# Ungated attention of a four-layer kernel: score matmuls on four 32-row quarters of TensorE, tiles of 512 queries

**Trace summary.** How to read it: one execution, slowest core, us unless ns; L and a number is a source line. 1 busy time by engine, 2 the same in 40 slices (tenths; PEclk the granted TensorE clock), 3 DMA queues, 4 the chain that set the end, 5 groups by cost and what they waited for, 6 DMA issues and landing times. The chain is left out here.

```text
span 2228.7 us, 30830 instructions; the slowest of 8 cores (2201.4 to 2228.7 us)
## 1 busy us (share of the span) xinstructions
PE 1811.7 (81%) x11638; PEld 1003.0 (45%) x11638; DVE 1721.0 (77%) x1312; ACT 1166.9 (52%) x2011; POOL 1278.1 (57%) x631
## 2 busy tenths in 40 slices
PE   7896448887887878878888876688498999899998
PEld 3332134444444544544444442144133333378886
DVE  1798459999999999999999993378355777245666
ACT  3584355756657575665757550400124666645554
POOL 0032249999999999999999991023000211234563
PEclk9898769999999999999999998889699999999999
DMA  2269971734517162442726207587800000000000
GB/s 63 66 210 220 256 206 52 188 98 90 183 41 228 50 202 77 100 174 52 217 57 209 57 11 226 136 151 78 67 0 1 2 2 2 2 1 4 8 8 11
DMA packets 122641, 212.01 MB, mean 95 GB/s; under 512 B 58472, under 2 KB 64736, under 8 KB 122176
## 3 DMA queue, kind: packets, MB, share of 16 engines
q1 hardware_dynamic: 122496, 210.05, 37.0%
HBM read 146.09 MB, written 63.92 MB: 94 GB/s over the span
## 5 line engine op out<-in xcount | busy, mean ns | idle before, releaser
L785 POOL TENSOR_TENSOR b_hid<-b_hid,b_c_row 128x1024 f32<-128x1024 f32 x240 | 568.3, 2377 | 38.2 <-ACT b_carry L842 38.0
L937 PE MATMUL b_p_op<-b_diag_b,b_dtx_t 128*128 128x128 f32 x3072 | 397.8, 283 | 166.3 <-DVE b_hid L898 158.1
L937 PEld LDWEIGHTS b_p_op<-b_diag_b,b_dtx_t 128*128 128x128 f32 x3072 | 363.0, 194 | 329.8 <-DVE b_hid L898 184.4
L775 POOL TENSOR_TENSOR b_inp<-ahead_room,ahead_b_row 128x1024 f32<-128x1024 f32 x192 | 456.5, 2378 | 0.0
L986 PE MATMUL b_p_y<-b_hid,kept_ident 64*64 64x512 f32 x3072 | 371.8, 594 | 1.7 <-DVE b_hid L904 0.9
L898 DVE TENSOR_TENSOR_SCAN b_hid<-b_decay,b_carry,b_p_op 128x1024 f32<-128x1024 f32 x144 | 336.1, 2334 | 4.5 <-PE b_p_op L937 3.0
L898 DVE TENSOR_TENSOR_SCAN b_hid<-b_p_op,b_carry,b_inp 128x1024 f32<-128x1024 f32 x144 | 336.5, 2337 | 0.0
L842 ACT ACTIVATE b_carry<-b_hid 128x1 f32<-128x1 f32 x384 | 76.3, 199 | 319.4 <-DVE b_hid L898 315.6
L1757 DVE TENSOR_REDUCE g_part_max<-g_p_x 128x1 f32<-128x1024 f32 x128 | 153.7, 1216 | 87.2 <-PE g_p_x L1868 87.2
L838 ACT ACTIVATE b_decay<-ahead_room,ahead_a_neg 128x1024 f32<-128x1024 f32 x192 | 217.6, 1133 | 0.0
L838 ACT ACTIVATE b_p_op<-ahead_room,ahead_a_neg 128x1024 f32<-128x1024 f32 x192 | 211.6, 1102 | 0.0
(11 more groups left out here) (233 smaller groups left out, 2609.2 us busy)
## 6 DMA issues: line engine op xcount, KB each, us to landing
b_c_row<-row_scratch SPq DMA_DIRECT2D x80, 512.0 KB, 12.0
ahead_b_row<-row_scratch SPq DMA_DIRECT2D x64, 512.0 KB, 12.2
dt_scratch<-a_dt SPq DMA_DIRECT2D x16, 768.0 KB, 11.2
dtx_scratch<-a_dtx SPq DMA_DIRECT2D x16, 768.0 KB, 10.7
ahead_room<-dt_scratch SPq DMA_DIRECT2D x24, 512.0 KB, 3.8
ahead_room<-dtx_scratch SPq DMA_DIRECT2D x24, 512.0 KB, 3.7
y_scratch<-b_y_sb SPq DMA_DIRECT2D x96, 128.0 KB, 2.5
gate_scratch<-a_gate SPq DMA_DIRECT2D x8, 768.0 KB, 4.5
```

The source lines that it names most:

```text
L775: pool.tensor_tensor(inp[:, turn % NI, :], dtx[:, g % 2, :], b_row[:, i, :], ALU.mult).then_inc(s["input_pool"], 1)
L785: pool.tensor_tensor(h, h, c_row[:, i, :], ALU.mult).then_inc(s["product_pool"], 1)
L937: mm = pe.matmul(p_op[:, u % NS, block_of(b)], dtx_t[:, g % 2, block_of(b)], diag_b[:, k, block_of(b)], start=True, stop=True)
```

**Timings so far.**

- time, median of 3 runs: 2236.11 us (2235.93 to 2237.95)
- profiled execution: 2230.45 us
- its span, slowest core (core 2): 2228.7 us
- spans of the 8 cores: 2201.4 to 2228.7 us
- mean granted TensorE clock, core 2: 0.949
- busy share of the span: PE, DVE, ACT, POOL: 81%, 77%, 52%, 57%
- PE busy from 2000 to 2190 us: 190.0 of 190 us, granted clock 1.00

**Task.**

```python
def _L3_conv_ref(x, Wt, bt, Wd, bd):
    LATENT = 96
    RDK = LATENT ** 0.5
    B, C, H, W = x.shape          # 4, 192, 64, 64 here
    N = H * W
    t = jnp.einsum('bchw,oc->bohw', x, Wt) + bt[None, :, None, None]
    Q, V, K = t[:, :LATENT], t[:, LATENT:2 * LATENT], t[:, 2 * LATENT:]
    Qf, Vf, Kf = (a.reshape(B, LATENT, N) for a in (Q, V, K))
    score = jnp.einsum('bcq,bck->bqk', Qf, Kf) / jnp.asarray(RDK, x.dtype)
    index = jax.nn.softmax(score, axis=1)
    out = jnp.einsum('bcq,bqk->bck', Vf, index).reshape(B, LATENT, H, W)
    out = jnp.einsum('bchw,oc->bohw', out, Wd) + bd[None, :, None, None]
    return out + x
```

**Change tried.** Tiles have 512 queries: a unit is 2 key blocks by 512 queries, 16 units to a tile, 4 tiles, again 64 units of 128 x 1024. Two units are made together. The 96 channels are cut into three parts of 32; the keys lie so that four consecutive key blocks stand in the four quarters of 32 partitions, and a transfer copies each tile's queries to all four quarters. A pair of units then takes 12 matmuls (3 parts, 4 quarters) of 32 rows by 512 columns, and its two PSUM slots are claimed at once and announced full at once. The keys are projected straight into the quarters, 128 columns a matmul. In a pair VectorE takes the maximum of the second unit first, ScalarE copies the first unit meanwhile, and copies the second after its maximum. The exponential runs 17 units behind and the weighing 18; the ring has 20 units, four of them in the room of x. Outputs still leave by 256 queries, and the last four units are weighed in halves. Order of all engines: scores n and n + 1, exponential n - 17, weighing n - 18, exponential n - 16, weighing n - 17.

```diff
--- before.py
+++ after.py
@@ -1517,7 +1517,32 @@
     nc.all_engine_barrier()
 
 
-KEYS_AHEAD = 3
+KEYS_AHEAD = 6
+LANE, LANES_PARTS = 32, 3
+
+
+def lane_rows(i):
+
+    return slice(i * LANE, (i + 1) * LANE)
+
+
+def project_keys(pe, to, w, x, g):
+
+    for part in range(LANES_PARTS):
+        for h in range(2):
+            for lane in range(4):
+                c = (4 * g + lane) * 128
+                mm = pe.matmul(to[lane_rows(lane), part * 128:(part + 1) * 128], w[:, h, lane_rows(part)], x[:, h, c:c + 128],
+                               start=(h == 0), stop=(h == 1), tile_position=(0, lane * LANE))
+    return mm
+
+
+def keys_out(act, ka, source, bias, g):
+
+    for part in range(LANES_PARTS):
+        ins = act.activation(ka[:, part, g, :], source[:, part * 128:(part + 1) * 128], ACT.Identity,
+                             bias=bias[:, part:part + 1])
+    return ins
 
 
 def gated_attention(nc, sem, x, kept, ka, rowmax_d):
...
-                    projected((what, n, 0), ka, kept.h_dim, kept.bias_k[:, 0:1])
+                    bank_filled(act, (what, n, 0))
+                    keys_out(act, ka, bank((what, n, 0)), kept.bias_k, n).then_inc(s["bank_taken"], 1)
                 elif what == "s" and n < LATE:
                     weights_of(n)
                 elif what == "s" and n % 2:
@@ -1954,7 +1980,8 @@
                     project((what, n, 0), wk, 128)
                 elif what == "key":
                     pe.wait_ge(s["out"], n + 1)
-                    project((what, n, 0), kept.h_wk, kept.h_dim)
+                    claim_bank((what, n, 0))
+                    project_keys(pe, bank((what, n, 0)), kept.h_wk, x, n).then_inc(s["bank_filled"], 1)
...
@@ -1983,62 +2010,73 @@
     SCALE = float(D) ** -0.5
     KB = L // 128
     PAIR = 2 * TT
-    TQ = 256
+    TQ = TT
+    PQ = TQ // 2
     NQ = OWN // TQ
     UB = PAIR // TQ
     UT = KB // UB
     UNITS = NQ * UT
     NSLOT = 3
-    RING = 16
+    RING, RING_OWN = 20, 16
     VB = 4
-    QC = TT
-    EXP, WEIGH = 10, 11
+    GROUP = 4
+    EXP, WEIGH = 17, 18
     DVE_TILE = NQ - 1
-
-    KEYS_AT, VALUES_AT, QUERIES_AT = 4, 8, 12
-    plan = [("own", 0), ("q", 0)]
-    fill = {n: [] for n in range(UNITS + WEIGH + 3)}
-    fill[KEYS_AT] += [("k", i) for i in range(KEYS_AHEAD, L // PAIR)]
-    for i in range(KB // VB):
-        fill[VALUES_AT + i].append(("v", i))
-    for i in range(1, OWN // QC):
-        fill[2 * i - 1].append(("own", i))
-        fill[QUERIES_AT * i].append(("q", i))
-    for n in range(UNITS + WEIGH + 3):
+    SPLIT_AT = UNITS - 4
+
+    fill = {n: [] for n in range(UNITS + WEIGH + 1)}
+    fill[0] = [("v", 2)]
+    fill[2] = [("own", 1), ("v", 3)]
+    fill[4] = [("v", 4)]
+    fill[6] = [("own", 2), ("v", 5)]
+    fill[8] = [("own", 3), ("v", 6)]
+    fill[10] = [("v", 7)]
+    fill[12] = [("q", 1)]
+    fill[14] = [("q", 2), ("q", 3)]
+    plan = [("own", 0)] + [("k", KEYS_AHEAD), ("v", 0), ("q", 0), ("v", 1), ("k", KEYS_AHEAD + 1)]
+
+    def weighing(n):
+
+        steps = []
+        if 0 <= n - EXP < UNITS:
+            steps.append(("exp", n - EXP))
+        m = n - WEIGH
+        if 0 <= m < SPLIT_AT:
+            steps.append(("weigh", m))
+            if m % UT == UT - 1:
+                steps.append(("sums", 2 * (m // UT)))
+        for i in range(2):
+            if m >= UT and m % UT == 2 * i:
+                p = 2 * (m // UT - 1) + i
+                steps += [("o", p), ("finish", p)]
+        return steps
+
+    for n in range(SPLIT_AT + WEIGH):
         t, u = n // UT, n % UT
-        if u == 1 and 0 < t <= NQ:
-            plan.append(("row", t - 1))
-        if n < UNITS:
-            plan.append(("s", n))
-        if u == UT - 1 and t < NQ:
-            plan.append(("top", t))
-        if u == 1 and 0 < t <= NQ and n < UNITS:
-            plan.append(("spread", t - 1))
-        if 0 <= n - EXP < UNITS:
-            plan.append(("exp", n - EXP))
-        m = n - WEIGH
-        if 0 <= m < UNITS:
-            plan.append(("weigh", m))
-            if m % UT == UT - 1:
-                plan.append(("sums", m // UT))
+        pair = [("s", n), ("s", n + 1)] if n < UNITS and n % 2 == 0 else []
+        if u == 0 and 1 <= t <= NQ:
+            plan.append(("turn", t - 1))
+            if t == 1:
+                plan += pair + [("spread", 0), ("row", 0)] + weighing(n)
+            else:
+                plan += weighing(n) + [("spread", t - 1), ("row", t - 1)] + pair
+        else:
+            plan += pair
+            if pair and u == UT - 2:
+                plan.append(("top", t))
+            plan += weighing(n)
         plan += fill[n]
-        if u == 0 and 0 < t <= NQ:
-            plan.append(("turn", t - 1))
-        if u == 1 and 0 < t <= NQ and n >= UNITS:
-            plan.append(("spread", t - 1))
-        if m >= UT and m % UT == 0:
-            plan += [("o", m // UT - 1), ("finish", m // UT - 1)]
-
-    EMPTIED_BY = {"k": "copied", "q": "copied", "v": "copied", "s": "max", "o": "normed"}
-    order = [e for e in plan if e[0] in EMPTIED_BY]
+    plan += [("half", (m, 0)) for m in range(SPLIT_AT, UNITS)] + [("sums", 2 * NQ - 2), ("half", (SPLIT_AT, 1))]
+    plan += [("o", 2 * NQ - 2), ("finish", 2 * NQ - 2)] + [("half", (m, 1)) for m in range(SPLIT_AT + 1, UNITS)]
+    plan += [("sums", 2 * NQ - 1), ("o", 2 * NQ - 1), ("finish", 2 * NQ - 1)]
+    exps = [n for what, n in plan if what == "exp"]
+    at_half = plan.index(("half", (SPLIT_AT, 0)))
+    plan = plan[:at_half] + [("exp", n) for n in range(len(exps), UNITS)] + plan[at_half:]
+
+    order = [e for e in plan if e[0] in ("k", "q", "v", "s", "o")]
     at = {key: n for n, key in enumerate(order)}
-    copies = [e for e in order if e[0] in ("k", "q", "v", "s")]
+    copies = [e for e in order if e[0] != "o"]
     copy_at = {key: n + 1 for n, key in enumerate(copies)}
...
-        ring = sb("ring", [128, RING, PAIR])
+        ring = sb("ring", [128, RING_OWN, PAIR])
...
+        x_room = x[:, :, :].rearrange("p h t -> p (h t)")
+        ring_late = x_room[:, 0:(RING - RING_OWN) * PAIR].rearrange("p (i t) -> p i t", t=PAIR)
+        lane_q = [room.rearrange("p (i q) -> p i q", q=TQ) for room in (
+            ahead.room[:, 2 * OWN:2 * OWN + LANES_PARTS * TQ], x_room[:, after_ring + 4 * TQ:after_ring + (4 + LANES_PARTS) * TQ])]
...
+        def maximum_turn(n):
+
+            return n if n % 2 else n + 2
+
+        def kept_scores(n):
+
+            i = n % RING
+            return ring[:, i, :] if i < RING_OWN else ring_late[:, i - RING_OWN, :]
...
+            def queries_to_lanes(t):
+                hold(sp, s["sp_go"], s["copied"], copy_at[("q", t)])
+                if t == 1:
+                    sp.wait_ge(s["picked"], OWN // TQ * SHARE)
+                    x_is_free(sp)
+                    sp.sem_inc(s["sp_go"], 1)
+                if t >= 2:
+                    sp.wait_ge(s["filled"], at[("s", (t - 1) * UT - 1)] + 1)
+                    sp.sem_inc(s["sp_go"], 1)
+                for part in range(LANES_PARTS):
+                    for lane in range(4):
+                        sp.dma_start(lane_q[t % 2][lane_rows(lane), part, :], qa[lane_rows(part), t * TQ:(t + 1) * TQ]
+                                     ).then_inc(s[f"q_lane{t % 2}"], 16)
+
+            for t in range(3):
+                queries_to_lanes(t)
+            for p in range(2 * NQ):
+                if p == 2:
+                    queries_to_lanes(3)
...
             def keep(n):
                 filled(act, ("s", n))
                 freed(act, s["weighed"], n, RING)
-                act.activation(ring[:, n % RING, :], slot(("s", n)), ACT.Copy).then_inc(s["copied"], 1)
+                if n % 2:
+                    act.wait_ge(s["max"], maximum_turn(n))
+                if n == RING_OWN:
+                    x_is_free(act)
+                    act.wait_ge(s["picked"], OWN // TQ * SHARE)
+                act.activation(kept_scores(n), slot(("s", n)), ACT.Copy).then_inc(s["copied"], 1)
...
             def maximum(n):
 
-                dve.wait_ge(s["copied"], copy_at[("s", n)])
-                if n % UT == 0:
-                    reach(dve, s["fold"], n // UT, 2, 0)
+                if n % 2:
+                    filled(dve, ("s", n))
+                else:
+                    dve.wait_ge(s["copied"], copy_at[("s", n)])
+                if n % UT == 1:
+                    reach(dve, s["fold"], n // UT, 1, 0)
                     dve.tensor_copy(peak[:, :], slot(("s", n))).then_inc(s["max"], 1)
                 else:
-                    dve.wait_ge(s["max"], n)
+                    dve.wait_ge(s["max"], maximum_turn(n) - 1)
                     dve.tensor_tensor(peak[:, :], slot(("s", n)), peak[:, :], ALU.max).then_inc(s["max"], 1)
 
             def fold(t):
...
-                elif what == "s":
+                elif what == "s" and n % 2 == 0:
+                    maximum(n + 1)
                     maximum(n)
...
             def scores(n):
```

(140 more changed lines are left out.)

36 lines of the change are left out of this document (18 added, 18 removed).

**Effect.** Run time went up by 1.5%.

Timed beside each other, the changed kernel took 2262.64 us (median of 10 runs) and the kernel before 2227.87 us (10 runs): ratio 1.0152, 95% interval 1.0127 to 1.0178. It is slower by 34.8 us. The profiled execution took 2273.64 us, its slowest core (core 1) 2271.7 us.

What follows compares the result with a forecast made beforehand. TensorE was taken to set the pace, held up by ScalarE's order. From first scores at 1954.6, terms 3, 50, 4, 191, 5, about 10, 28 and 12 end at 2257, 28 us more; 24 were forecast: 2260 us, range 2226 to 2284.

Steps and rivals of the forecast that it cites:

- a pair of units takes 8.3 us instead of 7.0: Middle of the last stage: scores 2.8, ScalarE's way to the exponential 3.4, one weighing 1.75, with hand-overs 8.3 us a pair.
- this stretch of 23 pairs: Pairs with weighing, after the first nine: 23 pairs at 8.3 us, 191 us, then turns and finishing 5.
- quarters make the scores of a pair 0.7 us shorter: Scores on TensorE: about 2.8 us instead of 3.5 a pair, which would save 22 us over 32 pairs.
- 3 us for key pieces and the transfer of queries: Start of the last stage: first scores 3 us later, for key pieces and the transfer of queries.
- the sum's 28 us: Whole kernel: the terms end at 2257 against a span of 2228.7, 28 us more, of which 24 were forecast.
- nine pairs without weighing 50 us, 4 more for projections and turns: First nine pairs: 5.5 us each, as the next waits for two maxima (2.45), 50 us; projections and turns beside them 4.
- 50 us from the last scores to the end: End of the stage: about 10 us until the last tile's first exponential, 16 weighings 28, last outputs 12.
- The strongest rival: Middle pairs: exponentials don't hold TensorE up, a pair lasts 2.8 + 3.5, 46 us come back, 2214 us; faster had 0.16.

**Why the prediction was right, and which term of it was not.**

**Main cause, shown.** The change made the kernel slower by 1.5% (2262.64 against 2227.87 us, 34.8 us) because TensorE, which sets the pace of this stage, now waits for ScalarE's exponentials: 22 times, 34.0 us in all, where it waited 0.4 us before. The new order asks for the exponential of unit n - 17 only one step before its weighing, and on ScalarE that exponential stands behind both copies of a pair of units that becomes full all at once. With the exponential moved one unit ahead (lag 16), the stage fell from 319.6 to 296.7 us; with the weighing moved one unit back (lag 19) instead, to 298.2 us. In both, a pair of units took 6.39 us instead of 8.24. So 23 of the 38 us that the stage had gained in length go with these waits. The other 15 stay: most of them are the later start (first scores 17.3 us after the stage's first matmul, before 6.8).

**Step: a pair of units takes 8.3 us instead of 7.0.** An undisturbed pair took 8.24. The prediction built it from the scores (forecast 2.8 us, measured 2.79), the way through ScalarE to the exponential (forecast 3.4; 3.46 from the start of ScalarE's first copy to the start of the weighing) and one weighing (1.75; 1.86). It came from reading the order in which each in-order engine would meet its work, not from busy shares: those said that ScalarE was idle nearly half of the time, and it still was, 3.98 us ahead of each pair. The prediction gave this stretch of 23 pairs 191 us and 5 for turns and finishing, 196; it took 191.6 in all on core 1, so this term was 4 us too long.

**Step: quarters make the scores of a pair 0.7 us shorter.** Against the kernel before this holds for the scores alone (3.5 us before, by 7.07 for four units; 2.79 after), though the step was not sound: it cited a row in which one instruction starts 0.51 us behind another, and six of those are 3.1 us, not 2.8. That 2.8 came out is luck as far as the cited row goes; the matmuls of one quarter follow each other 0.53 and then 0.43 us apart in the measured pair. For the pair as a whole the size was high. With the exponential one unit ahead, everything else kept, and the scores made by four matmuls of 96 rows instead of twelve of 32, a pair took 6.87 us instead of 6.39, and the stage 16.0 us longer. The scores alone differ by 0.64 us (3.43 to 2.79), but the two weighings between them last 3.60 us beside scores on quarters and 3.44 beside scores on the whole array (3.50 in the kernel before). The Trainium skill, "TensorEngine Tiling (Array Packing)", section Tiling Modes, states that changing the tiling mode drains TensorE; the 0.16 us that the weighings are longer beside quarters agrees with it, but no run isolated the drain. The same page, section Performance Considerations, states that tiling speeds up TensorE but not the emptying of PSUM. This trace agrees: the two copies still take 1.02 us each and the two maxima 2.55 us together, and what hangs on them became the limit.

**Step: 3 us for key pieces and the transfer of queries.** This term was mis-sized: the first scores start 10.5 us later in the stage (17.3 instead of 6.8 us, medians of the cores). The twelve copies of the queries into the four quarters leave one queue over 7.37 us, and TensorE idled 6.53 us for the last; two key pieces and two value projections ahead of the scores are the rest. With half of the transfers issued from ScalarE's queue the wait was 3.29 us. The prediction put 3 us on key pieces and transfer together and did not count how many transfers leave one behind the other. These 7.5 us are the largest of the errors between the sum's 28 us and the stage's 38.

**Step: nine pairs without weighing 50 us, 4 more for projections and turns.** On core 1 they took 56.6 us (1970.07 to 2026.71), against 54. The value projections (2.02 us each) hid in the waits for the slots, but not wholly: pairs with one beside them started 5.7 us apart, not 5.5, and the wait ahead of the next scores, 0.9 us, ended with the copy of the value projection.

**Step: 50 us from the last scores to the end.** It took 53.3 us, against 34.0 before. In the profiled cores the last tile's first weighing starts 12.4 us behind the last scores (before 9.8), and behind the last weighing lie 9.2 us (before 8.9). Between them are 31.7 us instead of 15.3: the last tile has sixteen units to weigh instead of eight (14 us more at 1.75), with the output matmuls of the halves between them. That first weighing, core 1 after, then core 2 before:

```profile
2230.76 1.08 PE L2430 MATMUL h_p_o<-h_ring,h_va 128*97 128x256 f32 x4 [2.10 <-ACT h_o_sb L2226]
...
2204.51 1.94 PE L2316 MATMUL h_p_o<-h_ring,h_va 128*97 128x256 f32 x8 [1.61 <-ACT h_o_sb L2140]
```

Twenty units are weighed after the last scores instead of twelve. These eight were moved there out of the middle, 14 us that are no loss by themselves.

**The strongest rival** said that the exponentials don't hold TensorE up and that the kernel takes 2214 us. The waits of 1.63 us refute it for the change as it is. Even with them gone the rival's gain does not come: with the exponential at lag 16 and half of the first transfers on a second queue the kernel is still 0.56% slower than before (1.0039 to 1.0072). With lag 16 alone the stage's balance against before is +11.9 us up to the first scores, 225.3 instead of 240.5 us (-15.2) for all scores, and +18.7 us after them. Of the -15.2 and the +18.7, 14 us are the eight weighings that only changed places. Without them -1 us is left for all scores and +5 us behind them, beside the later start. So the quarters' gain, by 0.64 us a pair about 20 us (an estimate), hardly shows: on core 7 TensorE idled 21.4 us ahead of scores and projections between the first pair and the last, where it idled 0.8 us in the kernel before. Both slots of a pair are claimed at once, of three, and this is the likely cause; no run isolates it. The rival's sum had no term for such waits, and the prediction's had one in the first nine pairs only.

**The number.** The forecast of 2260 us lies 3 us from the measured 2262.64, closer than the forecast change deserves: it started from 2236.11 us for the kernel before, which took 2227.87 us when timed beside the changed one. Its sum starts from scores at 1954.6 us, where the cited row cuts in; on that core they began at 1954.0. The change was forecast as +24 us, 28 by the sum, and measured as +34.8. In the stage the start took 7.5 us more than its term, the nine pairs 2.6 and the end 3.3, and the 23 pairs 4 us less; that the total lay close is in part luck.

**What to carry to other kernels.**

When two steps on an engine are joined into one that announces its results at once, follow every other in-order engine through one period and ask what stands ahead of the item that the next step needs; a lag between producer and consumer must be counted in whole periods of the new order, so a lag of one unit that was enough for single units is not enough for pairs. An idle engine with a low busy share can still be the one that all wait for. When a faster layout needs the operands copied, count the transfers that leave one queue, not only the latency of one, and remember that larger tiles lengthen both ends of the pipeline, where nothing overlaps.

**What the runs showed of the hardware.**

Twelve transfers of 64 KB each between places in SBUF left SyncE's queue about 0.6 us apart (7.37 us for twelve) and moved about 100 GB/s meanwhile (101 from 1962.50 to 1970.00 us on core 1); from two queues they moved 185 GB/s (1951.00 to 1955.20 us on core 2), and their issuing took 4.2 us. The Trainium skill, "DMA: Bandwidth & Descriptors", section Issuing engines are not separate DMA queues, states that issuing from several engines only saves the time of issuing, "which is usually small relative to the DMA itself"; here it was not small: 7.37 us of issuing against 2.0 us from an issue to its landing.

TensorE's clock fell for a short while behind its longer waits in the middle of the stage, where it was granted 1.00 in the kernel before (2000 to 2190 us). With the exponential 16 units behind, windows of core 7 (columns: window, length, then busy us of PE, PEld, DVE, ACT, POOL with counts, granted clock, share of DMA, GB/s):

```profile
2079.50:2089.00 9.50, 6.46 (x32) 2.52 (x33) 9.25 (x6) 3.81 (x5) 9.50 (x5) 1.00 0.09 24
2089.00:2093.60 4.60, 4.58 (x25) 1.86 (x26) 0.00 (x0) 1.62 (x2) 4.60 (x3) 0.63 0.42 107
2093.60:2110.00 16.40, 16.40 (x76) 5.96 (x77) 7.35 (x6) 11.14 (x12) 2.01 (x1) 1.00 0.07 17
```

After a stretch in which TensorE worked 6.46 of 9.50 us and had just idled 3.01, the next scores ran at a granted clock of 0.63, between 1.2 and 2.4 GHz, and took 4.55 us instead of 2.86. So this wait cost 1.7 us more than its own length. The same happened to the first pair of the stage with the change, after 6.53 us of idling (granted clock 0.62), though there the first scores of the kernel before ran low too on some cores (0.50 on core 2, 1.00 on core 5). With the scores on the whole array, on core 3, the scores behind a wait of 2.04 us ran at 0.51 and took 6.90 us instead of 3.43. Waits of 1.63 us in every pair, with the change itself, left the clock at 1.00 (2035 to 2080 us).

VectorE's additions of the output (scalar_tensor_tensor, 128 x 256) took 2.37 us each while GpSimd worked (4.74 us for two), and 0.44 us each at the end of the changed kernel, where GpSimd had no work:

```profile
2248.38 0.88 DVE L2303 SCALAR_TENSOR_TENSOR h_out<-h_out,h_bias_o,ahead_room 128x256 f32<-128x256 f32 x2
```

In the kernel with the scores on the whole array the same two additions took 22.67 and 22.64 us on cores 2 and 3. On core 3 they ended at 2172.21, 0.7 us behind a row of eight GpSimd additions that ended at 2171.54; TensorE waited 18.4 us for what stood behind them. In those two places VectorE stood at this work for as long as GpSimd had work in a row. No run here changed GpSimd's load alone, so the cause is read from the times, not shown.
